# Inverse roots, loads and running sums of an exponentially gated cross attention

## The edit

It has three parts, all in `stage_l3_xattn`. The five loads are issued by SP at the start of the norm's block, through `beside`, and counted in a semaphore of their own, `C.l3x_in`, which the blocks' clearing leaves alone; `CT` is allocated ahead of the norm for that. The two `running` become two `tensor_tensor_scan` each, one for each half (128x128). And the inverse root goes from POOL to VectorE: `roots()`, at step 4 ahead of `add_offset`, takes a first value from the bits of the variance (one `tensor_scalar` on integers) and two Newton steps of three operations each, all on 128x64; `root`, `var_done` and `rs_done` go.

```diff
@@ -3323,26 +3323,27 @@
         gt = sb("gt", [P, NB, HEADS])
         em = sb("em", [P, NB, HEADS])
         H = sb("H", [P, NB, HEADS, HD + 1])
-        with nc.sbuf_tensor("l3x_XN", [P, NB * DM], F32) as XN:
-            normalise_all(nc, C, sems, "l3x_n", X, XN, turned=XT)
-
         with ExitStack() as y:
             sy = lambda n, shape: y.enter_context(nc.sbuf_tensor(f"l3x1_{n}", shape, F32))
             CT = sy("CT", [P, NB * DM])
+
+            def load(sp):
+                sp.dma_start(wg[:, :, :], d["l3x_wg"]).then_inc(C.l3x_in, 16)
+                sp.dma_start(gb[:, :], d["l3x_gb"]).then_inc(C.l3x_in, 16)
+                sp.dma_start(CT[:, :], d["ctxT_rows"]).then_inc(C.l3x_in, 16)
+                for i, n in enumerate(("l3x_gnw", "l3x_gnb")):
+                    sp.dma_start(gn[:, i, :], row_bcast(d[n], DM)).then_inc(C.l3x_in, 16)
+            with nc.sbuf_tensor("l3x_XN", [P, NB * DM], F32) as XN:
+                normalise_all(nc, C, sems, "l3x_n", X, XN, turned=XT, beside=load)
             GT = sy("GT", [2 * HEADS, NB * P])
-            it, ft, u, v, w = [sy(n, [P, 2, P]) for n in ("it", "ft", "u", "v", "w")]
+            it, ft, u, v = [sy(n, [P, 2, P]) for n in ("it", "ft", "u", "v")]
             G = [y.enter_context(nc.psum_tensor(f"l3x1_G{i}", [P, 512], F32)) for i in range(2)]
             T = y.enter_context(nc.psum_tensor("l3x1_T", [P, 512], F32))
-            (w_in, kv_done, g_mm, g_done, g_out, g_in, steps, abs_done, ln_done, em_done, m_out,
-             t_mm, exp_done) = sems(13)
+            (kv_done, g_mm, g_done, g_out, g_in, steps, abs_done, ln_done, em_done, m_out,
+             t_mm, exp_done) = sems(12)
             with nc.Block() as block:
                 @block.sync
                 def _(sp):
-                    sp.dma_start(wg[:, :, :], d["l3x_wg"]).then_inc(w_in, 16)
-                    sp.dma_start(gb[:, :], d["l3x_gb"]).then_inc(w_in, 16)
-                    sp.dma_start(CT[:, :], d["ctxT_rows"]).then_inc(w_in, 16)
-                    for i, n in enumerate(("l3x_gnw", "l3x_gnb")):
-                        sp.dma_start(gn[:, i, :], row_bcast(d[n], DM)).then_inc(w_in, 16)
                     sp.wait_ge(g_done, NB // 4)
                     sp.dma_start(g_dram, GT[:, :]).then_inc(g_out, 16)
                     sp.wait_ge(g_out, 16)
@@ -3374,7 +3375,7 @@
 
                 @block.scalar
                 def _(act):
-                    act.wait_ge(w_in, 80)
+                    act.wait_ge(C.l3x_in, 80)
                     for g in range(NB // 4):
                         act.wait_ge(g_mm, g + 1)
                         nc.scalar.activation(GT[:, g * 512:(g + 1) * 512], G[g % 2][0:16, :], ACT.Identity,
@@ -3389,7 +3390,7 @@
                 @block.vector
                 def _(dve):
                     chain = Chain(dve, steps)
-                    dve.wait_ge(w_in, 80)
+                    dve.wait_ge(C.l3x_in, 80)
 
                     nc.vector.tensor_tensor(wg[:, 1, :], wg[:, 1, :], wg[:, 2, :], ALU.add).then_inc(kv_done, 1)
 
@@ -3399,14 +3400,17 @@
                     dve.wait_ge(ln_done, 1)
                     chain.add(nc.vector.scalar_tensor_tensor(ft[:, :, :], ft[:, :, :], 0.0, u[:, :, :], ALU.min,
                                                              ALU.subtract))
-                    F = running(nc, chain, ft, v, w, ALU.add)
                     chain.wait()
-                    chain.add(nc.vector.tensor_tensor(it[:, :, :], it[:, :, :], F[:, :, :], ALU.subtract))
+                    for half in range(2):
+                        chain.add(nc.vector.tensor_tensor_scan(v[:, half, :], C.ones, ft[:, half, :], 0.0, ALU.mult, ALU.add))
                     chain.wait()
-                    M = running(nc, chain, it, u, w if F is v else v, ALU.max)
-                    assert M is u
+                    chain.add(nc.vector.tensor_tensor(it[:, :, :], it[:, :, :], v[:, :, :], ALU.subtract))
                     chain.wait()
-                    nc.vector.tensor_tensor(ft[:, :, :], M[:, :, :], F[:, :, :], ALU.add).then_inc(em_done, 1)
+                    for half in range(2):
+                        chain.add(nc.vector.tensor_tensor_scan(u[:, half, :], it[:, half, :], it[:, half, :], it[:, half, 0:1],
+                                                               ALU.max, ALU.max))
+                    chain.wait()
+                    nc.vector.tensor_tensor(ft[:, :, :], u[:, :, :], v[:, :, :], ALU.add).then_inc(em_done, 1)
                     dve.wait_ge(t_mm, 1)
                     flat = lambda t: t[:, :, :].rearrange("p b h -> p (b h)")
                     nc.vector.tensor_copy(flat(gt), T[:, 0:ROWS])
@@ -3428,12 +3432,12 @@
             nd = sy("nd", [P, 2, 4, P])
             o = sy("o", [P, per, HD])
             o2 = sy("o2", [P, per, HD])
-            r, var, rs = [sy(n, [P, per]) for n in ("r", "var", "rs")]
+            r, var, rs, half_rs = [sy(n, [P, per]) for n in ("r", "var", "rs", "half_rs")]
             S = y.enter_context(nc.psum_tensor("l3x2_S", [P, 4 * 512], F32))
             ND = y.enter_context(nc.psum_tensor("l3x2_ND", [P, 512], F32))
             O = [y.enter_context(nc.psum_tensor(f"l3x2_O{i}", [P, 512], F32)) for i in range(2)]
             (m_in0, m_in1, m_in2, m_in3, k_in0, k_in1, v_in0, v_in1, exp_done, mask_done, q_done, s_mm, c_done, nd_mm,
-             nd_done, o_mm, o_done, steps, var_done, rs_done) = sems(20)
+             nd_done, o_mm, o_done, steps) = sems(18)
             m_in, k_in, v_in = [m_in0, m_in1, m_in2, m_in3], [k_in0, k_in1], [v_in0, v_in1]
             strips = S[:, :].rearrange("p (r s c) -> p r s c", r=4, s=2)
             sums = H[:, :, :, :].rearrange("p b h k -> p (b h) k")
@@ -3469,16 +3473,9 @@
                         pool.tensor_tensor(Mb[:, b % 4, :, :], Mb[:, b % 4, :, :], bcast_mid(C.late, HEADS),
                                            ALU.add).then_inc(mask_done, 1)
 
-                    def root(q):
-                        wait(pool, var_done, q + 1)
-                        pool.tensor_tensor(rs[:, :], var[:, :], C.neghalf.to_broadcast([P, per]),
-                                           ALU.pow).then_inc(rs_done, 1)
                     for b in range(NB):
                         spread(b)
                         mask(b)
-                        if b >= SEQS and b % SEQS == SEQS - 2:
-                            root(b // SEQS - 1)
-                    root(PARTS - 1)
 
                 @block.tensor
                 def _(pe):
@@ -3559,15 +3556,28 @@
                         chain.wait()
                         chain.add(nc.vector.tensor_tensor(var[:, :], var[:, :], r[:, :], ALU.mult))
                         chain.wait()
-                        nc.vector.tensor_scalar(var[:, :], var[:, :], 1.0 / HD, LN_EPS, ALU.mult,
-                                                ALU.add).then_inc(var_done, 1)
+                        chain.add(nc.vector.tensor_scalar(var[:, :], var[:, :], 1.0 / HD, LN_EPS, ALU.mult, ALU.add))
+
+                    def roots():
+                        chain.wait()
+                        chain.add(nc.vector.tensor_scalar(rs[:, :].bitcast(I32), var[:, :].bitcast(I32), -0.5,
+                                                          float(0x5F1FFFF9), ALU.mult, ALU.add))
+                        for scale, plus in ((-0.703952253, 2.38924456 * 0.703952253), (-0.5, 1.5)):
+                            chain.wait()
+                            chain.add(nc.vector.tensor_tensor(half_rs[:, :], rs[:, :], rs[:, :], ALU.mult))
+                            chain.wait()
+                            chain.add(nc.vector.scalar_tensor_tensor(half_rs[:, :], half_rs[:, :], scale, var[:, :],
+                                                                     ALU.mult, ALU.mult))
+                            chain.wait()
+                            chain.add(nc.vector.scalar_tensor_tensor(rs[:, :], half_rs[:, :], plus, rs[:, :], ALU.add,
+                                                                     ALU.mult))
 
                     def add_offset(q):
                         rows = X[:, q * SEQS * DM:(q + 1) * SEQS * DM].rearrange("p (b c) -> p b c", c=DM)
                         chain.add(nc.vector.tensor_tensor(rows, rows, bcast_mid(gn[:, 1, :], SEQS), ALU.add))
 
                     def apply(q, own):
-                        wait(dve, rs_done, q + 1)
+                        chain.wait()
                         chain.add(nc.vector.tensor_tensor(r[:, :], r[:, :], rs[:, :], ALU.mult))
                         chain.wait()
                         chain.add(nc.vector.tensor_tensor(o[:, :, :], sums[:, own, 0:HD], bcast_in(r[:, :], HD), ALU.mult))
@@ -3593,6 +3603,7 @@
                         elif i == 3:
                             variances()
                         elif i == 4:
+                            roots()
                             add_offset(q)
                         elif i == 5:
                             apply(q, own)
```

(1 more changed line is left out.)

## What the kernel has to compute

```python
gate_in = concatenate([q, k, v])               # q: normed x; k = v = context
itilde = einsum('bsd,hd->bhs', gate_in, Wi_w) + Wi_b
ftilde = einsum('bsd,hd->bhs', gate_in, Wf_w) + Wf_b
csum = cumsum(log_sigmoid(ftilde))
Dtilde = where(mask, csum[..., :, None] - csum[..., None, :], -inf) + itilde[..., None, :]
max_d = max(Dtilde, axis=-1)
C = einsum('bhid,bhjd->bhij', qh, kh) * exp(Dtilde - max_d) / TAU
H = einsum('bhij,bhjd->bhid', C, vh) / (maximum(abs(sum(C)), exp(-max_d)) + 1e-6)
out = (H - mean(H)) / sqrt(var(H) + 1e-5) * gn_w + gn_b      # per token and head
x = x + out
```

## The kernel as it stood

| | us |
|---|---|
| median of 3 runs | 4400.9 (4399.59 to 4417.81) |
| span of the profiled execution | 4397.2 |
| PE busy | 3371.4 (77%) |
| DVE busy | 2676.7 (61%) |
| ACT busy | 2406.0 (55%) |
| POOL busy | 2082.2 (47%) |
| from the start of the stage's norm to the end of its last block | 3534.9 to 3778.7 |

### Its profile

How to read it: one execution, slowest core, us unless ns; L and a number is a source line. 1 busy time by engine, 2 the same in 40 slices (tenths; PEclk the granted TensorE clock), 3 DMA queues, 4 the chain that set the end, 5 groups by cost and what they waited for, 6 DMA issues and landing times. The chain is left out here.

```text
span 4397.2 us, 90180 instructions
## 1 busy us (share of the span) xinstructions
PE 3371.4 (77%) x29623; PEld 2547.2 (58%) x29623; DVE 2676.7 (61%) x5579; ACT 2406.0 (55%) x9469; POOL 2082.2 (47%) x2524
## 2 busy tenths in 40 slices
PE   7969869778889899981989727375999937397366
PEld 4646545567768688861656514364888724265266
DVE  5857769856656566658868774143666526588212
ACT  5959834444434377760449611143787827397154
POOL 3534269879934233321645307302666428454443
PEclk8979989989989899995989859798999969698588
DMA  6013300100000000000000331584000024200076
GB/s 94 2 29 50 41 24 1 43 7 1 1 31 2 5 5 5 4 3 6 3 8 12 66 66 53 146 244 125 20 20 19 11 66 152 49 2 2 27 258 240
DMA packets 381100, 213.48 MB, mean 49 GB/s; under 512 B 215752, under 2 KB 357335, under 8 KB 379397
## 3 DMA queue, kind: packets, MB, share of 16 engines
q1 hardware_dynamic: 347030, 172.49, 15.6%
q0 software_dynamic: 12544, 25.39, 1.9%
q10 hardware_dynamic: 21120, 10.49, 0.8%
HBM read 156.61 MB, written 54.30 MB: 48 GB/s over the span
## 5 line engine op out<-in xcount | busy, mean ns | idle before, releaser
L2066 POOL TENSOR_TENSOR l1x_Sx<-l1x_Sx,l1x_sm 128x512 f32<-128x512 f32 x128 | 133.1, 1039 | 290.4 <-DVE l1x_sm L2241 290.4
L2081 POOL DMA_INDIRECT l3a_parts<-l2f_results,l2f_idx x128 | 132.1, 1032 | 256.9 <-SPq L2052 232.5
L2326 ACT ACTIVATE l1x_Sx<-l1x_Sx,l1x_nmx 128x128 f32<-128x128 f32 x512 | 199.2, 394 | 33.5 <-DVE l1x_nmx L2235 33.5
L2326 ACT ACTIVATE l3a_Sx<-l3a_Sx,l3a_nmx 128x128 f32<-128x128 f32 x512 | 199.3, 396 | 32.2 <-DVE l3a_nmx L2235 32.2
L2066 POOL TENSOR_TENSOR l3a_Sx<-l3a_Sx,l3a_sm 128x512 f32<-128x512 f32 x128 | 133.4, 1042 | 170.3 <-DVE l3a_sm L2241 168.7
L3144 POOL DMA_INDIRECT l2f_sorted<-l2f_XS,l2f_idx x128 | 124.7, 974 | 150.1 <-SPq L2770 108.5
L1060 PEld LDWEIGHTS l0f_acc<-l0f_d_xk,l0f_d_Z 128*128 128x128 f32 x1024 | 124.7, 191 | 114.0 <-POOL l0f_d_Z L1028 113.0
L507 ACT ACTIVATE l2x_Pr<-l2x_S,l2x_nmx 128x128 f32<-128x128 f32 x512 | 183.1, 418 | 0.5 <-DVE l2x_nmx L443 0.5
L944 ACT ACTIVATE l0x_Pr<-l0x_S,l0x_nmx 128x128 f32<-128x128 f32 x512 | 181.0, 402 | 3.5 <-DVE l0x_nmx L861 2.6
L507 ACT ACTIVATE l3f_Pr<-l3f_S,l3f_nmx 128x128 f32<-128x128 f32 x512 | 182.3, 406 | 0.0
L507 ACT ACTIVATE l0a_Pr<-l0a_S,l0a_nmx 128x128 f32<-128x128 f32 x512 | 182.0, 402 | 0.5 <-DVE l0a_nmx L443 0.5
(11 more groups left out here) (708 smaller groups left out, 11851.2 us busy)
## 6 DMA issues: line engine op xcount, KB each, us to landing
l3f_b_W<-in_l3f_we SPq DMA_DIRECT2D x72, 514.0 KB, 5.4
l2f_b_W<-in_l2f_w SPq DMA_DIRECT2D x160, 192.0 KB, 3.0
l3x_Mb<-l3x_dram_max SPq DMA_DIRECT2D x32, 512.0 KB, 4.2
l2f_sorted<-l2f_blank SPq DMA_DIRECT2D x1, 10400.0 KB, 62.2
l2f_b_xb<-l2f_sorted SPq DMA_DIRECT2D x40, 260.0 KB, 3.3
l2f_results<-l2f_b_ys ACTq DMA_DIRECT2D x40, 256.0 KB, 3.8
l3f_sorted<-l3f_blank SPq DMA_DIRECT2D x1, 4680.0 KB
l3f_b_xb<-l3f_sorted SPq DMA_DIRECT2D x18, 260.0 KB, 5.6
```

What stands on the lines that cost most here:

```text
L2066: pool.tensor_tensor(quad(Sx, s, q), quad(Sx, s, q), bcast_in(sm[:, s, 4 * q:4 * q + 4], P), ALU.mult).then_inc(w_done, 1)
L2081: pool.indirect_dma_start(parts[:, b % 4, i, :], None, rows[:, :], bass.IndirectOffsetOnAxis(idx[:, i, b:b + 1], 0), bounds_check=rows.sha ...
L2326: ins = nc.scalar.activation(Sx[:, s, h, :], Sx[:, s, h, :], ACT.Exp, bias=nmx[:, s, h:h + 1], accum_out=sm[:, s, h:h + 1])
```

## Expected

The stage was taken as a chain of waits, 249 us of 4397.2. Loads with gate clock 10.5, scans 5.4, tail 8.3 and loop roots 6.6 sum to 30.8 us: 4400.9 to 4370, range 4352 to 4384.

## Timing with the edit

The kernel now needs 1.0% less time.

The changed kernel takes 4364.3 us (median of four runs, 4357.7 to 4368.6) against 4408.6 for four runs of the kernel before: ratio 0.9898, interval 0.9877 to 0.9918. A second measurement gave 0.9913 (0.9895 to 0.9932); it leaves out one slow run of 5489.7 us at a granted clock of 0.60. So the kernel is about 1% faster, by 38 to 45 us. The forecast was 31 us and 4370, in a range of 4352 to 4384. It was counted from 4400.9, the median of three runs before; a fourth run, 4416.4, moved that median to 4408.6. The span of the profiled execution went from 4397.2 to 4355.8.

The account below looks back on a forecast made before the run.

Parts of the forecast that it names:

- rival 1: Loop over sequences: VectorE slips between masks, so the loop gives 18 us and the kernel takes 4358; chance 0.25.
- Loads: Gap behind the norm: loads issued beside the norm are hidden, saving 9.7 us.
- The 0.8 us for TensorE's clock: First gate matmuls behind the norm: a shorter pause keeps TensorE's clock up, 0.8 us gained, bounds 0 and 1.7.
- Scans: Running sums and maxima: four scans replace 28 instructions, gaining 5.4 us, bounds 6.0 and 3.1.
- The walk through step 4: Loop: VectorE's seven operations meet masks and spreads, next `weigh` after 8.2 us, a loss of 5.0, bounds 0.9 and 7.0.
- The clock behind it: Loop behind step 4: TensorE, idle some 5 us, falls to half clock, costing 2.3 us, bounds 0 and 2.9.
- 0.45 for step 3 and 0.8 for steps 6 and 7: Loop: VectorE's small operations in these steps now meet masks, losses in us counted in each part's 8.6.
- 2.2 us saved, three times: Loop: each of three parts loses 8.6 us instead of 10.8, 6.6 us saved in all.
- The tail: Behind the last variances: VectorE's seven small operations replace the wait for POOL's root, saving 8.3 us.
- the third stall: Loop before the change: POOL's last root there costs 10.8 us like the others, its second half behind the last `weigh`.
- the roots in the loop: Loop over 32 sequences: moving the roots from POOL to VectorE saves 6.6 us in all.

Follow-up runs that it names:

- experiment 1: The kernel before with only one of the three edits: loads alone ratio 0.9975, scans alone 0.9989, roots alone 0.9932.
- Experiment 2: The changed kernel without POOL's causal mask, or with a fill in its place; first to last `weigh` 102.96 us and 108.6 us, against 115.9.
- roots_only: The kernel before with only the inverse roots moved to VectorE; ratio 0.9932 to the kernel before.
- clock_short: The changed kernel with four added matmuls into an unused bank where TensorE idles around step 4 of the first two parts; ratio 0.9896 to the kernel before.
- one_newton: The changed kernel with one Newton step instead of two, so four small operations in step 4; first to last `weigh` 116.15 us, against 115.9.
- offset_first: The changed kernel with the four offset additions moved out of step 4, ahead of the first `weigh`; ratio 0.9875 to the kernel before.

## Review

### Why the forecast held, and where it was off

The time fell into the range, and its nearness to 4370 is in part luck. The forecast was counted from 4400.9; from 4408.6 it would have been 4378, still in the range. The change itself was 44 us, nearer to rival 1 (42.7 us) than to the forecast (30.8). Term by term:

- **Loads**: right, 9.6 for 9.7 us; experiment 1 shows them alone. The 0.8 us for TensorE's clock was wrong: the first pair of gate matmuls already takes 1.89 us, although the pause ahead is only 1.99 us; the half level that the router of layer 2 fell to so soon was the better guide, and the lower bound, 0, nearly the value (0.1).
- **Scans**: right, 5.5 for 5.4. One takes 0.41 and 0.47 us, near the 0.42 chosen, the time of a plain operation on twice the elements. The Trainium skill ("DVE: opcode table, instruction layouts, handler registers and perf-mode slots", Datapath and trigger behaviour) states half throughput for the scan. The 0.41 us agree with it; the maximum is a little slower.
- **The walk through step 4**: right in each step for the first part. Operation 1 behind the mask, 2 behind `spread`, 3 and 4 free, 5 behind the second mask, 6 behind `spread`, 7 and the offset ahead of the third: 8.2 us forecast, 7.86 measured. Experiment 2 shows the cause: without masks the gap is 3.94.
- **The clock behind it**: it fell as forecast. The cost was 1.4 us (4.58 - 3.20), not 2.3. I had added 0.45 for step 3 and 0.8 for steps 6 and 7. In the first part they cost nothing, because a single held operation fits the 2.0 us that VectorE has; in the second step 6 cost 0.6. From step 3 to step 7 the first part lost 6.0 us and the second 6.3; I had 8.6 for each.
- **The third part** is the step that failed: "2.2 us saved, three times". The walk has "a `mask` (2.0 us) and a `spread` (0.6) in every period", but POOL is two to three sequences ahead and does its last mask before step 4 of the third part begins, so nothing stands in VectorE's way. It lost 0.7 us there instead of 8.6. The trace before had the rows for that. When `weigh` 29 starts there (3737.22), only one of the 32 masks is left, and it stands behind the root; without the root it had to come earlier:

```profile
3747.02 2.00 POOL L3469 TENSOR_TENSOR l3x_Mb<-l3x_Mb,const_tile 128x1024 f32<-128x1024 f32 x1
```

- **The tail**: 8.4 us from the root for the 8.3 forecast, plus the 2.4 us between the last `weigh` and the last part. These I had counted as the second half of the third stall, and the walk gave them back there.
- **The other gaps of the loop** gave 2.5 us that I did not have, 0.6 of them in the second gap and most of the rest behind steps 0 and 1. `roots_only` and the repeated profile show them scatter by as much (a loop of 117.3 us in the second profile).

So the sign and the mechanism stood, and the size of three terms of four; the fourth, the roots in the loop, gave 18.9 us instead of 6.6. The loop and tail together were 29.7 us instead of 14.9. Of the 14.8 us more, 7.3 come from the third part (9.5 saved, not 2.2), 4.8 from the first two (4.8 and 4.4 saved, not 2.2 each), 2.5 from the other gaps and the rest from the root of the tail. Rival 1 (18 us from the loop) had the size right for a wrong reason: in the first two parts VectorE did not slip between masks (gaps of 7.86 and 7.51 us, not 4 to 6), and in the third the masks were over.

### What to carry to other kernels

Work that moves from POOL to VectorE does not leave POOL behind: while POOL runs instructions that read SBUF, each small VectorE operation with two inputs (here also the one-input `tensor_scalar`) can cost one POOL instruction, so count operations against masks in time, and put at most as many in one slot as pass between two of them. Walk it for every repetition, the last too: a queue that runs dry early frees the others. And where a stall ends, look whether TensorE had been idle before it, for its clock belongs to the bill.

### What the runs showed of the hardware

- POOL's power of 128x64 took 10.5 us and held no VectorE operation up (1.22 us for an addition of two SBUF inputs beside it), while its plain additions hold them for their whole length. By the lock of the Trainium skill ("SBUF — State Buffer", Who interferes with whom) the power, which reads SBUF too, should have held it.
- A fill on POOL held up a `tensor_scalar` with one input (1.75 us instead of 0.19) and not a `tensor_tensor` with two (1.22). Not every operation with one input is held: in the trace before, a `tensor_reduce` over 128x1024 beside a mask (3731.60) took 1.21 us, as long as in the tail, where POOL was idle (1.22).
- `tensor_scalar` on int32, 128x64, takes 0.19 us, as on float32.
- TensorE's clock was at 1.2 GHz (granted 0.50 to 0.51, or eight matmuls in 1.08 us) after 4.77, 4.41, 2.93 and 2.75 us without work, and at 2.4 GHz, 0.64 us for the eight, after 1.03 and 1.67 us in `clock_short`. The length of the idle time alone does not tell it. These are the first eight matmuls behind 3.39 us without work, in `one_newton` and then in `offset_first`:

```profile
3689.24 1.08 PE L3500 MATMUL l3x_ND<-l3x_Ct,l3x_vn 128*32 128x256 f32 x8 [3.39 <-issue]
```

```profile
3660.88 0.64 PE L3500 MATMUL l3x_ND<-l3x_Ct,l3x_vn 128*32 128x256 f32 x8 [3.39 <-issue]
```

In `offset_first` the granted clock from 3661 to 3664 was 0.69, so it fell while TensorE was at work again. What decides the moment stays open.
